# Third layer of a four-layer model: modulation, first norm and first head weights in one block; second norm batch by batch in the last block

**Trace summary.** How to read it: one execution, slowest core, us unless ns; L and a number is a source line. 1 busy time by engine, 2 the same in 40 slices (tenths; PEclk the granted TensorE clock), 3 DMA queues, 4 the chain that set the end, 5 groups by cost and what they waited for, 6 DMA issues and landing times. The chain is left out here.

```text
span 6037.8 us, 320264 instructions
## 1 busy us (share of the span) xinstructions
PE 5533.0 (92%) x135456; PEld 4380.4 (73%) x135456; DVE 3730.8 (62%) x18240; ACT 2580.6 (43%) x12707; POOL 2411.2 (40%) x7584
## 2 busy tenths in 40 slices
PE   4999999999999999999999997799868999999599
PEld 4999999999999999999999996233234555554244
DVE  5666666666666666666666664465636777776633
ACT  2444444444444444444444442354514555554311
POOL 3555555555555555555555553121112333332300
PEclk9999999999999999999999999799969999999799
DMA  3000000000000000000000000000014444443100
GB/s 121 5 5 5 5 5 5 5 5 5 5 5 5 5 5 5 5 5 5 5 5 5 5 5 3 21 22 22 22 42 87 83 82 85 78 81 67 56 14 14
DMA packets 329797, 153.72 MB, mean 25 GB/s; under 512 B 281136, under 2 KB 318000, under 8 KB 327216
## 3 DMA queue, kind: packets, MB, share of 16 engines
q1 hardware_dynamic: 328368, 133.41, 9.9%
HBM read 49.46 MB, written 4.19 MB: 9 GB/s over the span
## 5 line engine op out<-in xcount | busy, mean ns | idle before, releaser
L166 PE MATMUL osc<-tanh_parts,coupling_lo 128*128 128x4 f16 x32768 | 1192.6, 166 | 117.4 <-ACT tanh_parts L270 86.8
L188 PE MATMUL osc<-tanh_parts,coupling_hi 128*128 128x8 f16 x32768 | 1192.3, 168 | 52.2 <-issue 26.5
L270 ACT ACTIVATE tanh_parts<-q 128x8 f16<-128x8 f32 x3072 | 561.4, 209 | 1523.8 <-DVE q L440 1518.3
L166 PEld LDWEIGHTS osc<-tanh_parts,coupling_lo 128*128 128x128 f16 x32768 | 1046.0, 104 | 133.2 <-issue 101.0
L188 PEld LDWEIGHTS osc<-tanh_parts,coupling_hi 128*128 128x128 f16 x32768 | 1044.2, 104 | 94.7 <-issue 34.3
L202 PE MATMUL gates<-h_parts,w_hh_lo 128*128 128x4 f16 x24576 | 806.9, 166 | 41.8 <-DVE h_parts L366 30.8
L202 PE MATMUL gates<-h_parts,w_hh_hi 128*128 128x8 f16 x24576 | 815.9, 168 | 27.5 <-issue 26.8
L418 DVE TENSOR_TENSOR tanh_parts<-tanh,tanh_parts 128x16 f16<-128x16 f32 x2048 | 453.0, 221 | 529.3 <-ACT tanh L272 477.9
L202 PEld LDWEIGHTS gates<-h_parts,w_hh_lo 128*128 128x128 f16 x24576 | 740.2, 104 | 48.2 <-DVE h_parts L366 33.6
L440 DVE TENSOR_REDUCE q<-osc 128x8 f32<-128x24 f32 x3072 | 517.3, 181 | 412.7 <-PE osc L188 403.8
L202 PEld LDWEIGHTS gates<-h_parts,w_hh_hi 128*128 128x128 f16 x24576 | 743.9, 104 | 35.9 <-issue 34.8
(11 more groups left out here) (259 smaller groups left out, 10148.9 us busy)
## 6 DMA issues: line engine op xcount, KB each, us to landing
l_w_head<-in_qkv_w SPq DMA_DIRECT2D x48, 256.0 KB, 3.5
l_stage<-in_w SPq DMA_DIRECT2D x8, 1024.0 KB, 5.4
l_ada_w<-in_ada_w SPq DMA_DIRECT2D x1, 6144.0 KB, 17.3
x_time_major<-in_x SPq DMA_DIRECT2D x1, 4096.0 KB, 12.6
l_q_stack<-l_qh SPq DMA_DIRECT2D x128, 32.0 KB, 1.9
l_k_stack<-l_qh SPq DMA_DIRECT2D x128, 32.0 KB, 1.8
l_w_head<-in_out_w SPq DMA_DIRECT2D x16, 256.0 KB, 4.4
l_probT<-l_prob_parts SPq DMA_TRANSPOSE x256, 3.1
```

The costliest lines, as they stand in the source:

```text
L166: nc.tensor.matmul(OUT[h][:, 0, col:col + B], C[1][:, k, m * P:(m + 1) * P], TX[s % 2][:, k, 0:B], start=start, stop=False, skip_group_che ...
L188: r = nc.tensor.matmul(OUT[h][:, :, col:col + B], C[0][:, k, m * P:(m + 1) * P], TX[s % 2][:, k, :].rearrange("p (t b) -> p t b", t=2), st ...
L270: nc.scalar.activation(TX[s % 2][:, a:b, 0:B], kcols(q, a, b).rearrange("p (k b) -> p k b", b=B), ACT.Tanh, scale=1 / held).then_inc(c["hi ...
```

**Timings so far.**

| What | us |
|---|---|
| median of 3 runs | 6024.75 |
| lowest, highest | 6013.99, 6028.84 |
| the profiled execution, its own time | 6039.55 |
| the profiled execution, its span | 6037.8 |
| PE busy | 5533.0 (92%) |
| DVE busy | 3730.8 (62%) |
| ACT busy | 2580.6 (43%) |
| POOL busy | 2411.2 (40%) |

**Reference program.**

```python
ada = (timestep_embed @ ada_w + ada_b)[:, None, :]
shift1, scale1, gate1, shift2, scale2, gate2 = jnp.split(ada, 6, axis=-1)
x1 = _ln(x) * (1.0 + scale1) + shift1
qkv = (x1 @ qkv_w + qkv_b).reshape(Bc, Tc, 3, H, DH)
...                                   # softmax attention
attn_out = attn_out @ out_w + out_b
x = x + gate1 * attn_out
x2 = _ln(x) * (1.0 + scale2) + shift2
h = jax.nn.gelu(x2 @ ffn_w1 + ffn_b1, approximate=False)
x = x + gate2 * (h @ ffn_w2 + ffn_b2)
```

**Patch.** Modulation, first norm and the first two heads' weights are in one block, with one order for each engine. The modulation weight lies half in a buffer of its own and half in the later residual tile Y, so Y is no longer cleared: the first eight outputs of attention write it. In the last block the hardware loop is written out, the weights are split in 16 pieces of 512 KB, and the gate, sum and norm of a batch stand between products of the batch before.

```diff
+            EARLY = 2 * K
+            AWY = Y[:, :, :, :].rearrange("p b k t -> p (b k t)")[:, 0:12 * D].rearrange("p (k n) -> p k n", k=2)
+            AWK = [AW[:, 0, :], AW[:, 1, :], AWY[:, 0, :], AWY[:, 1, :]]
...
+                    for tile, src in ((CT[:, :, :], cond), (AW[:, :, :], ada_in[:, 0:2, :]), (AWY, ada_in[:, 2:4, :]),
+                                      (ab[:, :], ada_b)):
+                        sp.dma_start(tile, src).then_inc(loaded, 16)
+                    load_head(sp, 0)
...
+                    sp.wait_ge(w_lo, 1)
+                    load_head(sp, 1)
...
+                    pe.wait_ge(consts, 1)
                     mean_of(0)
-                    for b in range(B):
-                        if b + 1 < B:
-                            mean_of(b + 1)
-                        variance_of(b)
+                    mean_of(1)
+                    variance_of(0)
+                    pe.wait_ge(loaded, 16 * 4)
+                    ada(0, EARLY)
+                    variance_of(1)
+                    mean_of(2)
+                    variance_of(2)
+                    mean_of(3)
+                    ada(EARLY, 4 * K)
+                    variance_of(3)
+                    ada(4 * K, 6 * K)
...
+                    centre(0)
+                    centre(1)
+                    scaled(0)
+                    dve.wait_ge(loaded, 16 * 4)
+                    modulation(0, EARLY, 1)
+                    scale_plus_one(SCALE1, 1)
+                    dve.wait_ge(mod_done, 1)
+                    modulated(0)
+                    low_weights(0)
+                    scaled(1)
+                    modulated(1)
+                    centre(2)
+                    scaled(2)
+                    modulated(2)
+                    centre(3)
+                    low_weights(1)
+                    scaled(3)
+                    modulated(3)
+                    modulation(EARLY, 6 * K, 2)
...
-                pe.wait_ge(y0, 1)
...
-                high_weights(0)
-                high_weights(1)
...
+                    if pair < B:
+                        ts(Y[:, b, m, :], PZ[m % 2][:, :], 1 / WSCALE, None, ALU.mult).then_inc(y_done, 1)
...
-        normed("n2", X2, SCALE2, SHIFT2, before=(GATE1, ob), weights=pieces)
...
+                for n in range(2 * PIECES):
+                    if n >= 2:
+                        sp.wait_ge(w_lo, n - 1)
...
+                def hidden(b, m):
+                    if m == 0:
+                        pe.wait_ge(split, (b + 1) * K)
+                        pe.wait_ge(w_lo, PIECES)
...
+                mean_of(0)
+                variance_of(0)
+                for b in range(B):
                     for m in range(F):
...
+                        hidden(b, m)
+                    if b + 1 < B:
+                        mean_of(b + 1)
                     for m in range(K):
...
+                        result(b, m)
+                        if m == 0 and b + 1 < B:
+                            variance_of(b + 1)
...
             def _(act):
-                with act.Fori(0, B) as b:
...
+                for n in range(4):
+                    high_weights(n)
+                squares(0)
+                for n in range(4, PIECES):
+                    high_weights(n)
+                root(0)
+                high(0)
+                for b in range(B):
                     for m in range(F):
...
+                        if b == 0 and m < PIECES:
+                            high_weights(PIECES + m)
+                    if b + 1 < B:
+                        squares(b + 1)
+                        root(b + 1)
+                        high(b + 1)
...
+                gate(0)
+                for n in range(4):
+                    low_weights(n)
+                centre(0)
+                for n in range(4, PIECES):
+                    low_weights(n)
+                finish(0)
+                for b in range(B):
                     for m in range(F):
...
+                        hidden_parts(b, m)
+                        if b == 0 and m < PIECES:
+                            low_weights(PIECES + m)
+                        if b == 0 and PIECES <= m < PIECES + B - 1:
+                            gate(m - PIECES + 1)
+                    if b + 1 < B:
+                        centre(b + 1)
+                    add_result(b, 0)
+                    if b + 1 < B:
+                        finish(b + 1)
+                    for m in range(1, K):
+                        add_result(b, m)
```

More of the change, by code:

```diff
@@ L1276, in layer3, with wait @@
     PARTS = ((0, 0), (0, 1), (1, 0))
[L1278 to L1291, removed]
+    def wait(eng, s, value):
+        if value > 0:
+            eng.wait_ge(s, value)
@@ new lines, in layer3, with load_head @@
+    with ExitStack() as c:
+        SETS = 4
+        X1 = [sb(f"x1_{n}", [P, B, K, T], F16, c=c) for n in ("hi", "lo")]
+        WF = sb("w_head", [P, 4 * D], c=c)
+        WQ = [[sb(f"wq{i}_{n}", [P, 4 * D], F16, c=c) for n in ("hi", "lo")] for i in range(SETS)]
+        w_in, w_hi, w_lo = (sem("a_" + n) for n in ("w_in", "w_hi", "w_lo"))
+        qkv_h = qkv_w.rearrange("(k p) (w h d) -> h p k w d", p=P, w=3, d=DH)
+        out_h = out_w.rearrange("(h p) n -> h p n", p=P)
+        def load_head(sp, head):
+            for w in range(3):
+                sp.dma_start(WF[:, w * D:(w + 1) * D].rearrange("p (k d) -> p k d", k=K),
+                             qkv_h[head, :, :, w, :]).then_inc(w_in, 16)
+            sp.dma_start(WF[:, 3 * D:], out_h[head, :, :]).then_inc(w_in, 16)
+        with ExitStack() as c2:
+            EARLY = 2 * K
+            SQX, XC = ([sb(f"n1_{n}{i}", [P, K, T], c=c2) for i in range(2)] for n in ("sqx", "xc"))
+            STD, RSTD = sb("n1_std", [P, T], c=c2), sb("n1_rstd", [P, T], c=c2)
+            AW, CT, ab = sb("ada_w", [P, 2, 6 * D], c=c2), sb("cond", [P, K, B], c=c2), sb("ada_b", [P, 6 * K], c=c2)
+            AWY = Y[:, :, :, :].rearrange("p b k t -> p (b k t)")[:, 0:12 * D].rearrange("p (k n) -> p k n", k=2)
+            AWK = [AW[:, 0, :], AW[:, 1, :], AWY[:, 0, :], AWY[:, 1, :]]
+            ada_in = ada_w.rearrange("(k p) n -> p k n", p=P)
+            loaded, ready, consts, ada_mm, mod_raw, mod_done, biases = (
+                sem(n) for n in ("loaded", "ready", "consts", "ada_mm", "mod_raw", "mod_done", "biases"))
+            mean, xc, sqx, var, std, rstd, xt, xn, hi, split = (
+                sem("n1_" + n) for n in ("mean", "xc", "sqx", "var", "std", "rstd", "xt", "xn", "hi", "split"))
@@ L1320, in variance_of, with ada, squares, root @@
                             pe.wait_ge(sqx, b * K + k + 1)
-                            r = mm(PO[b % 2][:, :], ones_d[:, :], SQX[:, k, :], start=(k == 0), stop=(k == K - 1))
+                            r = mm(PO[b % 2][:, :], ones_d[:, :], SQX[b % 2][:, k, :], start=(k == 0),
+                                   stop=(k == K - 1))
                         r.then_inc(var, 1)
-                    mean_of(0)
-                    for b in range(B):
-                        if b + 1 < B:
-                            mean_of(b + 1)
-                        variance_of(b)
+                    def ada(first, last):
+                        for m in range(first, last):
+                            for k in range(K):
+                                r = mm(PY[m >= EARLY][:, m * B:(m + 1) * B], AWK[k][:, m * P:(m + 1) * P], CT[:, k, :],
+                                       start=(k == 0), stop=(k == K - 1))
+                        if last in (EARLY, 6 * K):
+                            r.then_inc(ada_mm, 1)
+                    pe.wait_ge(consts, 1)
+                    mean_of(0)
+                    mean_of(1)
[9 more added lines that the diff above has]
+                    ada(4 * K, 6 * K)
                 @block.scalar
                 def _(act):
+                    def squares(b):
+                        for k in range(K):
+                            act.wait_ge(xc, b * K + k + 1)
+                            wait(act, var, b - 1)
+                            nc.scalar.activation(SQX[b % 2][:, k, :], XC[b % 2][:, k, :], ACT.Square).then_inc(sqx, 1)
+                    def root(b):
+                        act.wait_ge(var, b + 1)
+                        wait(act, rstd, b)
+                        nc.scalar.activation(STD[:, :], PO[b % 2][:, :], ACT.Sqrt, bias=eps[:, :]).then_inc(std, 1)
                     def high(b):
@@ L1335, in _ @@
+                    root(0)
+                    high_weights(0)
+                    root(1)
+                    high(0)
+                    squares(2)
+                    root(2)
+                    high(1)
+                    high_weights(1)
+                    squares(3)
+                    root(3)
+                    high(2)
+                    high(3)
+                @block.gpsimd
+                def _(pool):
                     for b in range(B):
                         for k in range(K):
```

(202 more changed lines are left out.)

99 lines of the change are left out of this document (42 added, 57 removed).

**Outcome.** Faster: a run takes 1.5% less time than it did.

| What | before | after |
|---|---|---|
| median, us | 6020.09 (4 runs) | 5931.33 (4 runs) |
| lowest, highest, us | 6013.99, 6028.84 | 5912.15, 5951.18 |
| profiled execution, its own time, us | 6039.55 | 5935.6 |
| profiled execution, span, us | 6037.8 | 5933.9 |
| PE busy, us | 5533.0 | 5516.9 |

The kernel became faster by 1.5%: ratio 0.9848, 95% interval 0.9827 to 0.9869, which is 91 us of 6020. The engines do nearly the same work; what went is waiting. Layers are numbered from zero here, so the third layer is the last of the four; it begins in the thirtieth slice of both pages.

The account below looks back on a forecast made before the run. TensorE's own work was to bound the front (saving 48 us); behind attention, 55 us earlier less what is given back nets 29. Together 77 us, from 6024.75 to 5948 us, range 5918 to 5980.

Parts of the forecast that it names:

- Front, forecast 48 us: Layer two's last update to first projection: TensorE's own 84 us plus about 8 of waits remain, saving 48 us.
- a few more: Modulation matmuls in front of the first projection: a higher clock during them would save a few more us, not summed.
- Head weights: Before the first projection: a head's weights are loaded and split during the norms instead of after them; no separate size.
- Attention, forecast 0: First projection to first gate: the prediction's sum has no term for this stretch.
- Hidden product earlier, forecast 55 us: Last block: first hidden product waits for batch 0's norm and w1's half pieces, starts near 5640, 55 us earlier.
- Given back, forecast 26 us: Last block's TensorE stream: three batches' norms cost 21 us, w2 splits some 3, loads and buffers another 2.
- loads and buffers: Last block: a further 2 us given back, beside the norms and the w2 splits.
- The prediction's way to a slower kernel: Norm chains (20 us) exposed three times, w2 stall 15 us, lower clock, front only 35: about 6030 us; slower 0.02.

**Why the prediction was right.**

The forecast was 5948 us, a gain of 77 us from 6024.75, and a range of 5918 to 5980. Measured were 5931.33 us and a gain of 91 us by the ratio (interval 79 to 104), 87.4 us in the third layer by the traces. The mechanism held in both halves, and each half was measured by itself: the kernel before with the new front alone (modulation, first norm and first head weights in one block) took 5949.70 against 6008.67 us (ratio 0.9906), with the new last block alone 5976.75 (ratio 0.9941), and 0.9906 times 0.9941 is the 0.9848 of the whole. The forecast gain was short by about 10 us of the 87.4.

**The main cause** is that idle stretches of TensorE were filled with work that had stood beside them, first of all in the front. The front is the stretch from the last update of layer two (layers are numbered from zero) to the first projection. With the modulation matmuls put ahead of the norms again, it went from 93.5 back to 141.2 us, of 145.1 before. That is 47.7 of the front's 51.6 us; TensorE's idle time in it rose from 13 to 54 us, and the modulation matmuls, which then ran wholly at the lower clock, took about 9 us more. Before, the norm's VectorE work could not begin until 20 us of load and 41 us of modulation were over. Behind attention, the norms of three batches and the splits of w2 went among the products: the first hidden product came 56.4 us earlier and 23.0 us were given back.

**Front, forecast 48 us, traces 51.6.** The step was that TensorE's own work (84 us), with a start and some waits, sets the front: 97 us, so 13 us beside the work. (Its terms, 84 us from 4397 and 8 us of waits, add up to 4489 and not to the 4491 that it used, a slip of 2 us.) TensorE was busy for 80.3 of the 93.5 us, so the 13 us held and the work was sized too large. The term is modulation: 41 us were charged and it ran in 11.6, 11.8 and 8.9 us, 32.3 together, because part of it met the higher clock. The variances gave back some of it: 14 to 16 us were charged, and the four took 3.61, 5.86, 5.67 and 5.54 us, 20.7 together, the last three begun at a granted clock of 0.50. So the sum came near partly by luck: one term was 9 us too large and another 5 to 7 too small. The prediction named the saving as "a few more" and left it out of the sum.

**Head weights.** Their load and split was to go under the norms. With it put back at the start of attention the front was 8.5 us longer, a sixth of the gain. This and the 47.7 us above add up to more than 51.6, so the two overlap.

**Attention, forecast 0, traces 2.4.** The step missed what the early weights of the second head do to the first round. Before, ScalarE split head 1 ahead of its work on the first queries and keys, and TensorE waited for these before the first scores, which began 12.2 us after the first projection; after, they began 10.0 us after it. The wait in the trace before:

```profile
4551.40 0.39 PE L1555 MATMUL l_pa<-l_kT_hi,l_q_hi 128*128 128x512 f16 x1 [2.39 <-POOL l_kT_lo L1672]
```

The kernel with both heads' weights late bears this out for the first scores: they came 12.2 us after the first projection again. But its attention took 1057.0 us, not 1059. It won the time back some 40 us later: twelve matmuls of an output product (a head's result times its output weights), behind a wait of 2.15 us, all ran at the higher clock there, in 2.6 us, and the same twelve took 4.3 us both before and after the change, where the clock fell just behind the same wait. So the late start is real, and what it costs at the end depends on where the clock falls, which nobody planned.

**Hidden product earlier, forecast 55 us, traces 56.4.** The stretch runs from the first gate to the first hidden product. Forecast were w1's weights until 31 us after the first gate and then 11 us of norm; the last piece of w1 was split 28 us after the gate, and the product began at 40.6, so one term was 3 us too long and the other 1.6 too short. With all of w2 split before the first hidden product, this began at 61.5 instead of 40.6. So about 21 of the 56.4 us came from moving w2, and the other 35.5 from the rest: the three later norms moved, half pieces, and one block less. That remainder was not taken apart further. The traces show where it lay: VectorE was busy for 83.0 of the 97.0 us before, for 37.9 of the 61.5 with w2 split first, and for 26.9 of the 40.6 after.

**Given back, forecast 26 us, traces 23.0.** The norms of three batches were put at 21 us by the row for a warm variance; they are six times 3.43, 20.6 us. The first batch's hidden products took 46.6 us, where the chain before had 43.82 for the same 192 matmuls. The prediction blamed w2's splits for 3 us; with them taken out, 45.4 us were left (5549.56 to 5594.93), so they are worth about 1.2. Of the other 1.6 us, 1.28 are one wait of TensorE behind the gates of a later batch on VectorE beside GpSimd's sums, which the last section reads; no run took it away. These terms make 23.4 us, and nothing is left for the 2 us that the prediction gave to loads and buffers.

**The prediction's way to a slower kernel** (norm chains exposed three times, w2 stalling the first batch by 15 us, 6030 us) did not happen: behind the first batch, TensorE's chain has no gap between the products and the six norm steps.

**What to carry to other kernels.**

When blocks with one busy engine each stand in a row, add up the work of the engine that ends last over all of them, and price the merged block by that sum, plus a start and a tail: here 84 us where the row of blocks took 145, measured 93.5. The sum holds only if the order lets the other chains start early: the same blocks merged, with the modulation first, took 141 us. Laying the work in order by hand pays where the second engine's chain (the norm on VectorE) can start in the first engine's wait for data. Work that is moved into the stream of a full engine costs its own time there, 20.6 us here, and that was worth it because it had stood in the way of the first product with everything that hangs on it.

**What the runs showed of the hardware.**

**The lower clock under a busy TensorE.** Before, 192 modulation matmuls of four columns ran back to back for 41 us, after 20.9 us of idle time, at a granted clock of 0.50, that is 1.2 of 2.4 GHz, though TensorE was never idle in them. Windows of the kernel before (window and length, then busy us and instructions of PE, PEld, DVE, ACT and POOL, then granted clock, DMA share, GB/s):

```profile
4396.00:4414.90 18.90, 0.00 (x0) 0.00 (x0) 0.17 (x2) 0.00 (x0) 6.92 (x1) 0.50 0.85 336
4414.90:4456.00 41.10, 41.07 (x192) 41.03 (x192) 0.00 (x0) 0.00 (x0) 0.00 (x0) 0.50 0.00 0
```

After, the same matmuls come behind matmuls of 512 columns. They begin at the higher clock and lose it while they run, three times out of three. Windows of the kernel after, for the time of the load and three stretches behind it:

```profile
4378.00:4398.00 20.00, 17.53 (x24) 5.27 (x24) 8.44 (x11) 4.42 (x7) 0.00 (x0) 0.91 0.86 334
4398.00:4409.60 11.60, 11.59 (x65) 11.59 (x65) 5.85 (x5) 4.51 (x4) 0.00 (x0) 0.60 0.26 63
4409.60:4439.40 29.80, 25.08 (x34) 7.89 (x35) 23.17 (x23) 9.85 (x15) 9.94 (x8) 0.81 0.12 36
4439.40:4451.20 11.80, 11.80 (x66) 11.80 (x64) 9.07 (x12) 2.53 (x4) 0.00 (x0) 0.58 0.00 0
```

In single rows of its timeline, groups of four of these matmuls start 0.45 us apart at first, and 0.85 us apart from 4401 on:

```profile
4399.37 0.59 PE L1344 MATMUL l_py<-l_cond,l_y 128*128 128x4 f32 x4
4399.82 0.59 PE L1344 MATMUL l_py<-l_cond,l_ada_w 128*128 128x4 f32 x4
...
4401.92 0.99 PE L1344 MATMUL l_py<-l_cond,l_y 128*128 128x4 f32 x4
4402.77 0.99 PE L1344 MATMUL l_py<-l_cond,l_ada_w 128*128 128x4 f32 x4
```

The Trainium skill, page "TensorE: Matmul & The Clock Gate", section "What's actually happening", names the same two levels and ties the lower one to an idle or cold engine. The two levels agree with these traces. The tie does not: the clock fell under a TensorE that the profile calls busy, and there the measurement decides. For a price, take both levels from rows: a third of these matmuls, 64 of them, takes 13.7 us at the lower clock (41.12 over three) and would take 7.2 at 0.45 for four. The three stretches after took 11.6, 11.8 and 8.9 us, and the variances right behind the first two began at 0.50 and took 5.86 and 5.54 us instead of 3.61.

**VectorE beside GpSimd.** In the last block, after, the four gates of batch 1 took 4.32 us together. The two begun before GpSimd's first sum took 0.54 us each; the other two, the cast and the subtraction behind them took 1.75, 1.74, 1.74 and 1.90 us. Each of these four ended 0.3 to 0.6 us behind one of GpSimd's four sums, which took 1.70 to 1.75 us each. Without a sum beside them, a gate took 0.54 us, a cast 0.42 and a subtraction 0.69. TensorE then waited 1.28 us for a ScalarE result that hung on them. First VectorE's rows, then GpSimd's and TensorE's, from the timelines of the kernel after:

```profile
5597.87 4.32 DVE L1910 TENSOR_SCALAR l_y<-l_y,l_ob,l_mod 128x512 f32<-128x512 f32 x4
5602.11 1.74 DVE L1939 CAST l_h_hi<-l_h_full 128x512 f16<-128x512 f32 x1
5603.89 1.90 DVE L1941 TENSOR_TENSOR l_h_lo<-l_h_full,l_h_hi 128x512 f16<-128x512 f32 x1
5605.71 1.90 DVE L1910 TENSOR_SCALAR l_y<-l_y,l_ob,l_mod 128x512 f32<-128x512 f32 x4
5607.53 0.42 DVE L1939 CAST l_h_hi<-l_h_full 128x512 f16<-128x512 f32 x1
...
5598.49 6.74 POOL L1891 TENSOR_TENSOR l_y<-l_y,x_time_major 128x512 f32<-128x512 f32 x4 [29.97 <-DVE l_y L1910]
...
5606.62 1.04 PE L1815 MATMUL l_po<-l_x_hi,l_w_hi 128*128 128x512 f16 x4 [1.28 <-ACT l_h_full L1877]
```

The Trainium skill, page "Trainium Architecture — The Big Picture", section "What this means for kernel authors", states that VectorE and GpSimd share a port pair on the on-chip memory under an exclusive lock. These rows agree with it, VectorE's instructions ending one by one behind GpSimd's; no run here took the GpSimd work away.
